# Attention stage with tokens laid out as (j, expert), keys of two tiles in one transpose, and the second softmax and the bias summed in PSUM

## The edit

- The host lays a group's 256 tokens out with (batch half, j) on partitions and the expert fastest, so that an expert's tokens are every eighth column of a transposed feature. The copies into the order by expert go; the products with W_l read their stationary operand with a step of eight elements.
- A group's softmax weights are no longer doubled and masked: the 64 keys of two tiles lie side by side and go through one transpose instead of two. The product with the context becomes four matmuls of a group, 64 rows deep and 64 columns wide, instead of two of 128x128.
- The second softmax: the maxima of a half are transposed in one transpose instead of four, mask, maxima and the negated batch maxima are added by six small matmuls of a half into PSUM, and the sums and weighted sums by five matmuls with 8 or 2 moving columns. The transpose of q2c goes.
- b_l is added by a matmul of one row and 256 columns for each pair of experts, instead of four additions on GpSimd.
- Warm-ups move 64 columns instead of 128, and their numbers change.
- ScalarE's tables are entered early by one-element activations. qT is loaded in four pieces instead of two, and all inputs lie in one DRAM tensor.

```diff
             def warm_up(n):
                 for _ in range(n):
-                    nc.tensor.matmul(psW, ones[:], ones[:], start=True, stop=True)
+                    nc.tensor.matmul(psW, ones[:], ones[:, 0:T], start=True, stop=True)
...
-            def spread_rows(n):
-                pe.wait_ge(m_ready, n + 1)
...
+            def transpose_m(n):
...
+                nc.tensor.transpose(psM[n][0:HT, 0:P], m[:, half(n)], ident)._wait_ge(m_ready, n + 1).then_inc(mt_done, 1)
+
+            def mask_rows(n):
+                if n == 1:
+                    pe.wait_ge(q2c_ready, 1)
+                nc.tensor.matmul(Q_m, ident, first[:, A_MASK:A_MASK + 2].unsqueeze(1).to_broadcast([P, HT, 2]),
+                                 start=True, stop=False, skip_group_check=True)
+                nc.tensor.matmul(Q_m, ident, m[:, half(n)].unsqueeze(2).to_broadcast([P, HT, 2]),
+                                 start=False, stop=False, skip_group_check=True)
+
+            def sub_max(n):
+                for b in range(2):
+                    last = nc.tensor.matmul(Q_m[b * T:(b + 1) * T], ones[0:HT, 0:T], spread[:, n, b, :, :].rearrange("k t h -> k (t h)"),
+                                            start=False, stop=True, skip_group_check=True)
...
+            def sum_rows(n):
+                nc.tensor.matmul(Q_den, ones[:], bw[:, half(n), :].rearrange("p t h -> p (t h)"), start=True,
+                                 stop=True)._wait_ge(bw_ready, n + 1)
                 for t in range(HT):
-                    last = nc.tensor.transpose(psM[:, t * P:(t + 1) * P], m[:, n * HT + t:n * HT + t + 1].to_broadcast([P, P]), ident)
...
-                    last = nc.tensor.matmul(psQ[t * Q:(t + 1) * Q, 0:D + 1], bexp[:, n * HT + t, :], c1[:, n * HT + t, :],
-                                            start=True, stop=True)
+                    last = nc.tensor.matmul(Q_rows[:, 2 * t:2 * t + 2], c[:, n * HT + t, :], bw[:, n * HT + t, :], start=True, stop=True)
                 last.then_inc(q2_done, 1)
...
             def transpose_a(g):
...
-                for t in range(TILES):
-                    last = nc.tensor.transpose(psA[:, t * P:(t + 1) * P], abd[:, g * TILES + t, :, :].rearrange("p h k -> p (h k)"),
-                                               ident)
+                nc.tensor.transpose(psA[:, 0:P], a[:, tiles(g), :].rearrange("p t k -> p (t k)"), ident)._wait_ge(a_ready, g + 1).then_inc(at_done, 1)
...
             def attend(g):
...
-                for t in range(TILES):
-                    tok = slice(g * GT + t * P, g * GT + (t + 1) * P)
-                    last = nc.tensor.matmul(psC2[g % 2][:, t * P:(t + 1) * P], q[:, g * TILES + t, :], aT[:, tok], start=True, stop=True)
+                for b in range(2):
+                    for t in range(TILES):
+                        k = slice(t * T, (t + 1) * T)
+                        last = nc.tensor.matmul(psC2[t][:, b * T:(b + 1) * T], q[k, g, b, :],
+                                                aT[k, g, b * T:(b + 1) * T], start=True, stop=True)
...
+            def bias_l(p):
...
+                nc.tensor.matmul(psZ[p][:, 0:2 * D].rearrange("p (e d) -> p e d", e=2), ones[0:1, :],
+                                 later[0:1, B_BL:B_BL + D].unsqueeze(1).to_broadcast([1, 2, D]),
+                                 start=True, stop=False, skip_group_check=True)
+
             def lin(p, n, feature):
                 for i in range(2):
-                    last = nc.tensor.matmul(psZ[p][:, i * D:(i + 1) * D], feature[:, 2 * p + i, :],
-                                            later[:, B_WL + n * D:B_WL + (n + 1) * D], start=(n == 0 and i == 0),
+                    last = nc.tensor.matmul(psZ[p][:, i * D:(i + 1) * D], expert(feature, 2 * p + i),
+                                            later[:, B_WL + n * D:B_WL + (n + 1) * D], start=False,
...
+        def expert(feature, e):
+            return feature[:].rearrange("p (r e) -> p r e", e=E)[:, :, e]
...
             pe.wait_ge(ones_ready, 1)
-            warm_up(18)
+            warm_up(20)
             transpose_c(0)
             warm_up(4)
             score_columns(0)
+            warm_up(4)
+            scores(0)
             score_columns(1)
             transpose_c(1)
             warm_up(4)
-            scores(0)
-            warm_up(2)
             scores(1)
-            warm_up(2)
             transpose_c(2)
             score_columns(2)
+            warm_up(4)
+            transpose_a(0)
+            transpose_m(0)
+            mask_rows(0)
+            warm_up(2)
+            scores(2)
             transpose_c(3)
-            warm_up(3)
-            scores(2)
-            spread_rows(0)
             score_columns(3)
-            transpose_a(0)
+            attend(0)
+            transpose_a(1)
+            sub_max(0)
             scores(3)
-            warm_up(2)
+            attend(1)
+            bias_l(0)
             lin_c(0)
...
         @block.vector
...
             moments(0)
             mean_var(0)
+            add_eps(0)
             moments(1)
-            add_eps(0)
-            moments(2)
             mean_var(1)
-            mean_var(2)
             add_eps(1)
             normalise(0)
-            moments(3)
+            moments(2)
+            mean_var(2)
```

More of the change, by code:

```diff
@@ L35, with offsets @@
 B_WL, B_BL, B_B1, B_COLS = 0, 4 * D, 5 * D, 5 * D + E * FC
+def offsets(NT):
+    sizes = (("x", P * NT * D), ("qT", D * NT * P), ("first", P * A_COLS), ("later", P * B_COLS), ("q", P * NT * D),
+             ("xe", P * E * D), ("b2", E * D), ("w", E * P * 2 * FC * P))
+    at, end = {}, 0
+    for name, size in sizes:
+        at[name] = end
+        end += size
+    at["end"] = end
+    return at
 def build(nc, NT):
@@ L40, in build, with piece @@
     HT = NT // 2
-    LAST = NG - 1
     assert NT * P == E * P and NG == 4
[L43 to L50, removed]
+    at = offsets(NT)
+    all_d = nc.dram_tensor("all", [at["end"]], F32, kind="ExternalInput").ap()
     out_d = nc.dram_tensor("out", [P, E, D], F32, kind="ExternalOutput").ap()
+    def piece(name, n, cols):
+        start = at[name] + n * P * cols
+        return all_d[start:start + P * cols].rearrange("(p k) -> p k", k=cols)
     with ExitStack() as es:
@@ L103, in build @@
         invden = sb("invden", [P, NT])
-        rden = sb("rden", [P, NT, 2])
         m = sb("m", [P, NT])
[L106 to L111, removed]
+        nbmax = sb("nbmax", [HT, 2, 2])
+        spread = sb("spread", [HT, 2, 2, HT, 2])
+        bw = sb("bw", [P, NT, 2])
+        rbden = sb("rbden", [P, 2, 2 * HT])
         q2c = sb("q2c", [D, NT, 2])
-        c = c1[:, :, 0:D]
         ident = identity[:]
[L118 to L125, removed]
+        bank = [es.enter_context(nc.psum_tensor(f"bank{n}", [P, 512], F32)) for n in range(6)]
+        bank67 = es.enter_context(nc.psum_tensor("bank67", [P, 2, 512], F32))
+        bank += [bank67[:, 0, :], bank67[:, 1, :]]
+        psT, psS, psA, psC2 = [bank[0], bank[1]], [bank[2], bank[3]], bank[4], [bank[6], bank[7]]
+        psM, psQ = [bank[1], bank[0]], bank[5]
+        psZ = [bank[1], bank[2], bank[3], bank[0]]
+        psX = [bank[5], bank[4]]
+        psH = [bank[6], bank[7], bank[1]]
+        psY = [bank[2], bank[3]]
+        psW = bank[6][:, 0:T]
         S_scores = [ps[:, 0:TILES * T].rearrange("p (t k) -> p t k", t=TILES) for ps in psS]
-        M_rows = psM[:].rearrange("p (t h k) -> p t h k", t=HT, h=2)
-        Q2_rows, Q2_den = psQ[:, 0:D], psQ[:, D:D + 1]
-        Q2 = psQ[:, 2 * P:3 * P]
+        Q_m = psQ[:, 0:2 * HT]
+        Q_den = psQ[:, P:P + 2 * HT]
+        Q_rows = psQ[:, 2 * P:2 * P + 2 * HT]
         x_in = [sem(f"x_in{g}") for g in range(NG)]
-        qT_in = [sem(f"qT_in{n}") for n in range(2)]
+        qT_in = [sem(f"qT_in{n}") for n in range(NG)]
         first_in, later_in, q_in, xe_in, b2_in = sem("first_in"), sem("later_in"), sem("q_in"), sem("xe_in"), sem("b2_in")
@@ L135, in build @@
         stored = sem("stored")
[L136 to L148, removed]
@@ new lines, in build @@
+        ct_done, ct_copied, s_done, nmax_ready, exp_done = sem("ct_done"), sem("ct_copied"), sem("s_done"), sem("nmax_ready"), sem("exp_done")
+        qc_ready = [sem(f"qc_ready{n}") for n in range(NG)]
+        invden_done, a_ready, at_done, at_copied = sem("invden_done"), sem("a_ready"), sem("at_done"), sem("at_copied")
+        c2q_done, c2q_copied, c_c2q_ready = sem("c2q_done"), sem("c2q_copied"), sem("c_c2q_ready")
+        m_ready, mt_done, nbmax_done, spread_ready = sem("m_ready"), sem("mt_done"), sem("nbmax_done"), sem("spread_ready")
@@ L152, in build @@
+        msub_done, bw_ready, q2_done, rbden_done, q2c_ready = sem("msub_done"), sem("bw_ready"), sem("q2_done"), sem("rbden_done"), sem("q2c_ready")
+        c_q2c_ready = [sem(f"c_q2c_ready{n}") for n in range(2)]
+        z_done, x2_ready, xr_ready = sem("z_done"), sem("x2_ready"), sem("xr_ready")
```

(165 more changed lines are left out.)

275 lines of the change are left out of this document (104 added, 171 removed).

## The computation

```python
def xattn(c, q, ...):                       # c = layernorm(x), q = ctx_1024, both (B, 64, 128), f32
    s = (c @ w_c + b_c)[:, :, None] + (q @ w_q + b_q)[:, None, :] + einsum('bcd,bqd,d->bcq', c, q, w_cq) + b_cq
    a = softmax(s, axis=2)
    c2q = einsum('bcq,bqd->bcd', a, q)
    b_att = softmax(max(s, axis=2), axis=1)
    q2c = einsum('bc,bcd->bd', b_att, c)[:, None, :]
    return concatenate([c, c2q, c * c2q, c * q2c], -1) @ W_l.T + b_l
x = x + xattn(layernorm(x), ctx_1024, ...)
# FFN: tokens 8e..8e+7 of each batch belong to expert e; W1 is 128 x 512, W2 512 x 128 for each of 8 experts
x = x + ffn(layernorm(x))                   # gelu(x @ W1 + b1) @ W2 + b2
```

## Where the time went without the edit

| what | value |
|---|---|
| time, median of 3 (lowest to highest) | 50.17 us (49.72 to 50.27) |
| the profiled execution's own time, its span | 50.02 us, 48.5 us |
| spans of the 8 cores, granted clock | 47.9 to 48.5 us, 0.998 to 1.0 |
| TensorE matmul busy, weight-load busy | 44.4 us (92%), 40.7 us (84%) |
| VectorE, ScalarE, GpSimd busy | 29.5, 17.8, 17.2 us |
| chain that ended last | TensorE 92% |
| 6 to 12 us: matmul, weight-load busy (of 6.00) | 5.79, 5.21 |
| 12 to 18 us (of 6.00) | 6.00, 4.64 |
| 18 to 24 us (of 6.00) | 5.97, 5.10 |
| 32 to 40 us (of 8.00) | 8.00 with 72 matmul records, 7.91 with 71 load records |
| first c2q part of W_l starts; last FFN matmul ends | 24.35 us; 46.2 us |

### One profiled run, no edit

The page is one execution under the profiler, slowest core; times in us unless marked ns, Lnnn a source line. Parts: engine busy times, 40 slices in busy tenths (PEclk is TensorE's granted clock), DMA queues, the critical chain, the costliest instruction groups (busy, mean ns, idle before and its releaser), DMA issues.

```text
span 48.5 us, 1200 instructions; the slowest of 8 cores (47.9 to 48.5 us)
## 1 busy us (share of the span) xinstructions
PE 44.4 (92%) x376; PEld 40.7 (84%) x376; DVE 29.5 (61%) x116; ACT 17.8 (37%) x48; POOL 17.2 (36%) x32
## 2 busy tenths in 40 slices
PE   0899999899999999999999999999999999999910
PEld 0899998878779689896888999869999999999900
DVE  0014069950782776669991899899988257834220
ACT  0000004943539749357300001239985307650000
POOL 2300019687032130399075147769394000000000
PEclk9999999999999999999999999999999999999999
DMA  0192798889989999999989600000000300003221
GB/s 0 43 167 75 221 273 107 183 305 320 311 260 294 291 375 423 416 385 358 274 274 331 230 30 0 0 0 0 0 0 0 108 14 0 0 0 108 97 65 54
DMA packets 3460, 7.75 MB, mean 160 GB/s; under 512 B 512, under 2 KB 1664, under 8 KB 3456
## 3 DMA queue, kind: packets, MB, share of 16 engines
q1 hardware_dynamic: 3456, 7.69, 52.9%
HBM read 7.16 MB, written 0.52 MB: 159 GB/s over the span
## 4 chain that ended last, share of the span: by engine, by line
PE 92%; issue 2%; DVE 1%; POOL 0%; DVEq 0%; POOLq 0%
PE bank L618 24%; PE bank L702 16%; PE bank L764 16%; PE bank L776 15%; PE bank L696 4%; PE bank L647 3%; PE bank L627 3%; PE bank L637 3%; PE bank L659 2%; PE bank L748 2%; PE bank L682 2%; PE bank L669 2%; PE bank L675 1%; DVE y L517 1%; POOL ones L226 0%
## 5 line engine op out<-in xcount | busy, mean ns | idle before, releaser
L618 PE MATMUL bank<-ones 128*128 128x128 f32 x70 | 12.2, 337 | 1.4 <-POOL ones L226 1.4
L618 PEld LDWEIGHTS bank<-ones 128*128 128x128 f32 x70 | 11.2, 247 | 1.6 <-issue 1.4
L764 PE MATMUL bank<-x2nT,w_sb 128*128 128x128 f32 x64 | 7.8, 277 | 0.0
L764 PEld LDWEIGHTS bank<-x2nT,w_sb 128*128 128x128 f32 x64 | 7.4, 192 | 0.4 <-issue 0.2
L776 PE MATMUL bank<-w_sb,h 128*128 128x128 f32 x64 | 7.6, 275 | 0.0
L776 PEld LDWEIGHTS bank<-w_sb,h 128*128 128x128 f32 x64 | 7.4, 192 | 0.0
L511 DVE TENSOR_TENSOR hb<-bank,later_sb 128x512 f32<-128x512 f32 x8 | 5.4, 683 | 1.4 <-PE bank L764 1.4
L336 ACT ACTIVATE h<-hb 128x512 f32<-128x512 f32 x8 | 4.9, 628 | 2.4 <-DVE hb L511 2.4
L394 DVE BATCH_NORM_STATS2 stat<-x_sb 128x6 f32<-128x128 f32 x8 | 1.9, 284 | 5.7 <-DMA x_sb<-x 5.7
L332 ACT ACTIVATE x2nT<-bank 128x256 f32<-128x256 f32 (+1 forms) x5 | 1.7, 341 | 9.2 <-PE bank L748 9.2
L235 POOL TENSOR_TENSOR rstd<-veps,mhalf 128x2 f32<-128x2 f32 x4 | 2.9, 726 | 6.0 <-DVE veps L407 5.9
(11 more groups left out here) (65 smaller groups left out, 68.2 us busy)
## 6 DMA issues: line engine op xcount, KB each, us to landing
w_sb<-w SPq DMA_DIRECT2D x8, 512.0 KB, 15.3
x_sb<-x SPq DMA_DIRECT2D x4, 128.0 KB, 4.8
qT_sb<-qT SPq DMA_DIRECT2D x2, 256.0 KB, 5.2
q_sb<-q SPq DMA_DIRECT2D x1, 512.0 KB, 8.0
xe_sb<-xe SPq DMA_DIRECT2D x1, 512.0 KB, 9.2
b_sb<-b SPq DMA_DIRECT2D x1, 512.0 KB, 13.7
out<-y SPq DMA_DIRECT2D x3, 128.0 KB, 1.7
later_sb<-later SPq DMA_DIRECT2D x1, 336.0 KB, 7.1
```

What stands on the lines that cost most here:

```text
L618: nc.tensor.matmul(psW, ones[:], ones[:], start=True, stop=True)
L764: last = nc.tensor.matmul(psH[e % 3][:, f * P:(f + 1) * P], w[:, e, 0, f * P:(f + 1) * P], x2nT[:, e, :], start=True, stop=True)
```

## On the chip

The edit cost 58.9% of the run time.

The changed kernel takes 79.58 us (median, 79.56 to 79.61), the kernel before beside it 50.22 us: a ratio of 1.589, 95% interval 1.583 to 1.596. The profiled execution took 79.56 us, with a span of 77.8 us.

A forecast was written before the change was run, and what follows sets the result against it. The prediction took TensorE to bound the kernel: its added and removed work summed to +3.1 us, less some 0.7 us of waits filled, giving +2.4 and so 52.6 us, range 48.2 to 55.0.

The forecast's parts named there:

- TensorE bounds the kernel: Whole kernel: the chain that ended last is 92% TensorE, with hardly a gap from 12 to 40 us.
- 3.1 us more work: TensorE work between its first transpose (8.7 us) and first c2q product (24.35 us): removals and additions sum to +3.1 us.
- 0.7 us of waits: TensorE's waits in the attention stage: the added work fills some 0.7 us of them, taken off the sum.
- the rest stays alike: TensorE work outside 8.7 us to 24.35 us, first transpose to first c2q product: claimed unchanged.
- 64-column warm-up: Warm-ups: fewer moving columns save nothing while 128 are loaded; 0.22 us each, 40 records instead of 36 cost 0.2 us.
- 0.22 us for each matmul that loads 128 columns: Small matmuls and warm-ups: fewer moving columns save nothing while 128 are loaded, so each costs 0.22 us.
- The step of eight, which no row priced: Stationary operand read in steps of eight: may load more slowly; given no size, only leans the range upward.
- b_l matmuls: Adding b_l on TensorE: 256 moving columns, 4 x 0.45 = 1.8 us added.
- The context product: 16 matmuls for 8: stays at 1.8 us if row halves overlap, gains 1.7 if not; 0.2 taken.
- the small matmuls for the batch maxima: Second softmax: batch maxima, with 64 columns loaded, add 0.4 us.
- The other side named in the forecast: Small matmuls bound by moving columns: warm-ups halve (-2.0), row sums and masks nearly free, near 48.4 us; faster 0.33.

## Looking back

### Why the prediction was wrong

The forecast was 52.6 us with a range to 55.0, on the argument that TensorE bounds the kernel and that the new attention stage gives it 3.1 us more work, less 0.7 us of waits. The changed kernel took 79.58 us. The main cause is TensorE's clock: up to about 52 us it ran at its lower level (1.2 GHz), where the kernel before had reached 2.4 GHz by 8 us. Of the 29.4 us lost, 15.4 came back with the level: 9.0 when the warm-ups moved 128 columns again, and 6.4 when, later in the series, the small matmuls were widened and TensorE's waits filled.

1. **That TensorE bounds the kernel held.** It is 92% of the chain that ended last, before and after, and no run shows a gain from the work taken off GpSimd and VectorE.

2. **The step that failed: "the rest stays alike", each record at the pace of the trace before.** The forecast took a 64-column warm-up to cost what a 128-column one does, and in time that held at the lower level: 36 records in 7.91 us with 64 columns, 21 in 4.58 us with 128, 0.22 us each. It concluded that narrowing them changes nothing. It changed the level, and with it the price of everything behind. With warm-ups of 128 columns put back alone the changed kernel took 70.55 instead of 79.58 us; with warm-ups of 64 columns alone the kernel before took 59.12 instead of 49.81 us. The first group of the trace had the clue: 36 warm-up records in 7.08 us are 0.20 us each, against 0.11 us later on, so the warm-ups are where the level is won. The Trainium skill, "TensorE: Matmul & The Clock Gate", section "What's actually happening", says that the throttled state is the default one and that activity releases it. The traces agree that the kernels start at the lower level; they also show the kernel before, with 64-column warm-ups that fill TensorE from 1.4 to 9.3 us by the profile, still at the lower level behind them (two transposes of c in 0.43 us, against 0.22 at the full level).

3. **The small matmuls cost more than their time.** The forecast took 0.22 us for each matmul that loads 128 columns, however few it moves, and that was right: five row-sum matmuls took 1.03 us at the full level. But with 128-column warm-ups and no step of eight (66.62 us) the granted clock still fell from 1.0 to 0.5, between 19 and 22 us by core, and it rose again only at 39 to 44 us, in the dense W_l products. Widening the small matmuls to 128 moving columns gave 64.25 us, filling TensorE's waits with 128-column warm-ups 63.92, both 60.22. So narrow work and waits together lower the level, for 6.4 us; as filling a wait also adds wide work, the runs don't say what idle time does by itself, and even with both a fall of about 3 us stayed on some cores.

4. **The step of eight, which no row priced, was left out of the sum.** With it alone the kernel before took 56.49 us, 6.7 more; a load of 128 such columns is paced at 0.24 instead of 0.11 us at the full level. In the changed kernel with 128-column warm-ups taking it out was worth 3.9 us (70.55 to 66.62). The Trainium skill, "Advanced Engine Details and Errata", section "SBUF Cachelines", has a penalty for accesses that each touch another 16-byte line; eight f32 are 32 bytes, and the more than doubled time of a load agrees. No run tried a smaller step, so that this line is the reason is not shown.

5. **The work was undersized, and the waits had the wrong sign.** In the 60.22 us run, on a core with the full level, the first transpose starts at 8.1 us and the first c2q product at 33.4: 25.3 us, against 15.6 before. 4.2 us of that are warm-ups put into waits; the other 5.5 us stand where 2.4 were forecast (3.1 of work, less 0.7 of waits that it fills; the written terms add up to 3.3 and not 3.1, a slip that changes nothing). The four b_l matmuls take 0.62 us each, 2.5 and not 1.8, and each group of four W_l records behind one takes 0.64 instead of 0.45, 0.8 us that the sum did not have. The context product takes 0.65 us a group, 2.6 and not 2.0 in all, and the small matmuls for the batch maxima 0.7 and not 0.4. Some 0.9 us of the 5.5 is the widening itself, an estimate from the same matmuls left narrow at the full level (0.59 for 0.65 us a context product, 0.24 for 0.37 the batch maxima of a half, 0.12 for 0.22 the masks, 1.03 for 1.12 the row sums). The forecast had work filling 0.7 us of waits. Instead TensorE waits for PSUM that others still read: 0.73 us until VectorE has read the batch maxima from the bank the last transpose of c needs, 0.76 us until the first half's q2c has left the bank of the second half's masks, and 0.43 us (0.19 in the changed kernel at the lower level) for ScalarE's copy of the context product, which has one buffer instead of two.

6. **The bills.** Undone one after the other: warm-up width 9.0 us (79.58 to 70.55), step of eight 3.9 (to 66.62), the second loss of the level 6.4 (to 60.22), and 10.4 us remain above the 49.84 of the kernel before, 9.7 of them the work and the filled waits of point 5. Another order would share them out otherwise, since the step costs 6.7 us where the level is full and less where it is not. The other side named in the forecast, small matmuls bound by the columns they move, near 48.4 us, is refuted by the sums over rows: at the full level five matmuls with 8 or 2 moving columns take 1.03 us, and five with 128 take 1.12 us.

### What to carry to other kernels

Before you price a change by the durations of the trace before, ask whether it touches what went with a change of TensorE's level here: the width of warm-ups, runs of matmuls that move a few columns, and short waits between them. Read the pace of records of one shape over the whole timeline and don't trust the busy share, or a granted clock that never changes, by itself. Save copies by a stationary operand read in steps only where they cost TensorE's path more than about 0.13 us for each load record that then has the step (128 f32 columns, step of eight), and count a matmul with 2 or 8 moving columns that loads 128 as a full one.

### What the runs showed of the hardware

- 64-column f32 matmuls with 128 loaded columns, back to back from 1.4 to 9.3 us, left TensorE at its lower level (36 records in 7.91 us); with 128-column ones it had risen by 8 us, and 40 records took 7.08 us.
- The granted clock read 1.00 in every window of the changed kernel though the pace was half up to some 52 us: 37 records from 12 to 18 us, 68 before. It showed 0.50 only in kernels where the level had once risen and then fell.
- At the full level a load of 128 f32 columns with a step of eight lasts 335 ns in the records against 191 without it, and the pace goes from 0.11 to 0.24 us; at the lower level the pace is 0.24 with the step (eight records of c2qT in 1.90 us) against 0.21 without (in 1.70 us). So the pace with the step is the same at both levels.
- The level fell though TensorE was busy for 3.57 of the 4.00 us in which it fell (20 to 24 us, 128-column warm-ups), and at different times on different cores of the same execution: with the small matmuls widened it fell near 20 us on one core and near 26 us on another, the mean granted clock was 0.89 to 0.94 and the spans 58.1 to 62.3 us.
